# The first batch's 512-token attention starts inside the emptying steps of the second feed-forward layer

### What does this kernel compute?

```python
x = x + 0.5 * ffn(layernorm(x))     # block 1
x = x + attn(layernorm(x))          # the 512-token attention
x = x + 0.5 * ffn(layernorm(x))     # block 2

def attn(x):                        # 16 heads of 8
    q, k, v = split(x @ W_attn.T + b_attn, 3)      # to 16 heads
    q, k = q * f, k * f                            # rotary factor
    att = softmax(causal(q @ k.T / sqrt(8)))
    return (att @ v) @ W_proj.T + b_proj

def ffn(x):                         # two layers, each:
    q, k, v = split(shift(x) @ wqkv, 3)            # 8 heads of 64
    q, k = rotary_xpos(l2norm(q) * qs, l2norm(k) * ksc)
    x = x + window_attention(q, k, v) @ wo         # windows of 64
    h = layernorm(shift(x)) * lg + lb
    a, g = split(h @ w1 + b1, 2)
    return x + (a * gelu(g)) @ w2 + b2             # the MLP
```

### What does the change do?

Block 1's emptying steps get a hand-written order (`handover`) in place of the generic steps; block 2 keeps the generic ones. In `handover`, the window scores of the first step no longer stand behind the norm of the first attention batch; the additions of the finished batches to `x` are spread over three steps; q, k and v of the first batch move from the fourth step to the second, behind its window scores; and seven score units of the first attention pair stand between the parts of the last batch's MLP, whose down product goes to PSUM bank 3 instead of 5 (the units use 5 and 6). The rounds no longer wait for the last batch: that wait moves to the first transposed unit (round 4). GpSimd's memsets for the first stack move from the start of the emptying steps to the border between layers 0 and 1 (`first_slot`).

```diff
+        AHEAD = 7
...
-            def mlp(t, newest, live):
+            def mlp_gate(t, newest, live):
...
+            def mlp_value(t, newest):
...
+            def mlp_down(t, newest, live, bank):
...
-                    last = mm(PS[:, 5, :], w2_s[0:HB[m], l, m, :], u_s[0:HB[m], m, :],
+                    last = mm(PS[:, bank, :], w2_s[0:HB[m], l, m, :], u_s[0:HB[m], m, :],
...
 # TensorE
+            def first_pairs(units):
+                for u in units:
+                    s_unit(u // 5, u % 5)
+
+            def handover():
+                _, t1, t2, t3, t4 = stages(1, BATCH, 0, False)
+                scores(t2)
+                project(t4)
+                p_transposes(t3, t2, tile(1, BATCH, 0, 5))
+                pe.wait_ge(qn_done, 32)
+                pe.wait_ge(v_ready, 32)
+                slot("centre", 0)
+                qk_transposes(t1)
+                pv(t3)
+                slot("variance", 0)
+
+                _, t1, t2, t3, t4 = stages(1, BATCH, 1, False)
+                scores(t2)
+                slot("q", 0)
+                slot("k", 0)
+                slot("v", 0)
+                project(t4)
+                p_transposes(t3, t2, None)
+                pv(t3)
+
+                _, t1, t2, t3, t4 = stages(1, BATCH, 2, False)
+                project(t4)
+                p_transposes(t3, t2, None)
+                pv(t3)
+
+                _, t1, t2, t3, t4 = stages(1, BATCH, 3, False)
+                project(t4)
+                mlp_centre(t4)
+                mlp_variance(t4)
+                first_pairs(range(0, 3))
+                pe.wait_ge(lnr_done, norm_index(1, BATCH - 1) + 1)
+                mlp_gate(t4, num(t4), False)
+                first_pairs(range(3, 5))
+
+                pe.wait_ge(m_f, 2)
+                pe.wait_ge(m_vp, 1)
+                mlp_value(t4, num(t4))
+                first_pairs(range(5, AHEAD))
+
+                mlp_down(t4, num(t4), False, 3)
...
-            def drain(block_no, j):
...
-                    for what in {0: ["centre"], 1: [], 2: ["variance"], 3: ["q", "k", "v"]}[j]:
-                        slot(what, 0)
...
-            pe.wait_ge(x_ready, 8)
             for r in range(ROUNDS):
                 work = slots(r)
+                if r == LAG:
+                    pe.wait_ge(y_ready, y_after(1, BATCH - 1))
                 for kind, i in ROUND:
-                    if kind == "scores" and r < PAIRS:
+                    if kind == "scores" and r < PAIRS and 5 * r + i >= AHEAD:
                         s_unit(r, i)
...
 # VectorE, the second to fourth step (the first: row maxima, add_half(0, 0), the rest)
+                _, t1, t2, t3, t4 = stages(1, BATCH, 1, False)
+                row_max(t2, 0)
+                row_max(t2, 1)
+                slot("q", 0)
+                slot("k", 0)
+                residual(t4)
+                pt_evict(t3)
+                reciprocal(t2)
+                add_half(1, 0)
+
+                _, t1, t2, t3, t4 = stages(1, BATCH, 2, False)
+                residual(t4)
+                pt_evict(t3)
+                add_half(2, 0)
+
+                t4 = stages(1, BATCH, 3, False)[4]
+                residual(t4)
+                mlp_copy(t4)
+                dve.wait_ge(m_v, 1)
+                first_pairs(range(0, 3))
+                mlp_norm(t4)
+                first_pairs(range(3, 5))
+                mlp(t4, bank=3, beside=lambda: first_pairs(range(5, AHEAD)))
...
-                if j == 0:
-                    for b in range(3):
-                        add_half(b, block_no)
...
 # ScalarE, the second step
+                softmax(t2, range(0, 4))
+                slot("k", 0)
+                softmax(t2, range(4, 8))
+                second_part(0)
+                slot("v", 0)
+                pt_evict(t3)
+                o_evict(t3)
...
 # GpSimd
+            def first_slot():
...
+                set_slot(0)
...
+            def handover():
+                step(1, BATCH, 0, live=False)
+                first_rest(0)
+                step(1, BATCH, 1, live=False)
+                second_rest(0)
```

More of the change, by code:

```diff
@@ L672, in mlp_variance @@
                 mm(o_ps, mean, nsq[:, 0, :], start=True, stop=True).then_inc(var_done, 1)
-            def mlp(t, newest, live):
+            def mlp_gate(t, newest, live):
                 L, b, _ = t
-                q, nq, l = norm_index(L, b), 4 * L + b, L % 2
-                g_ps, a_ps = (PS[:, 3, :], PS[:, 4, :], PS[:, 7, :]), (PS[:, 2, :], PS[:, 0, :], PS[:, 1, :])
+                q, l = norm_index(L, b), L % 2
+                g_ps = (PS[:, 3, :], PS[:, 4, :], PS[:, 7, :])
                 pe.wait_ge(hn_done, q + 1)
@@ L688, in mlp @@
                        stop=True).then_inc(g_done, 1)
+            def mlp_value(t, newest):
+                l, a_ps = t[0] % 2, (PS[:, 2, :], PS[:, 0, :], PS[:, 1, :])
                 for m in range(3):
@@ L695, in mlp @@
                        stop=True).then_inc(a_done, 1)
+            def mlp_down(t, newest, live, bank):
+                L, b, _ = t
+                nq, l = 4 * L + b, L % 2
                 for evicted in (qzhi_done, qzlo_done, kt_done):
@@ L727, in step @@
                 if mlp_due:
-                    mlp(t4, num(t0 if live else t4), live)
+                    newest = num(t0 if live else t4)
+                    mlp_gate(t4, newest, live)
+                    mlp_value(t4, newest)
+                    mlp_down(t4, newest, live, 5)
             def output(b):
@@ L820, in st_unit @@
                 last.then_inc(m_st, 1)
-            def drain(block_no, j):
-                if j == 0:
-                    pe.wait_ge(qn_done, 32 * (block_no + 1))
-                    pe.wait_ge(v_ready, 32 * (block_no + 1))
-                if block_no == 0:
-                    for what in {0: ["centre"], 1: [], 2: ["variance"], 3: ["q", "k", "v"]}[j]:
-                        slot(what, 0)
-                    if j == 3:
-                        pe.wait_ge(m_f, 2)
-                        pe.wait_ge(m_vp, 1)
-                else:
[L835 to L838, removed]
+            def first_pairs(units):
+                for u in units:
+                    s_unit(u // 5, u % 5)
@@ L840, in layers, with drain @@
+            def drain(j):
+                if j == 0:
+                    pe.wait_ge(qn_done, 64)
+                    pe.wait_ge(v_ready, 64)
+                if j < 3:
+                    output(j)
+                else:
+                    pe.wait_ge(out_sb, 3)
             def layers(block_no):
@@ L857, in layers @@
                             step(L, b, j)
-                for j in range(4):
-                    drain(block_no, j)
-                    step(L, BATCH, j, live=False)
+                if block_no == 0:
+                    handover()
+                else:
+                    for j in range(4):
+                        drain(j)
+                        step(L, BATCH, j, live=False)
             def norm_centre(b, wait_x):
@@ L1130, in exp_unit, with drain @@
                       ACT.Exp).then_inc(m_exp, 1)
[L1132 to L1138, removed]
+            def handover():
+                _, t1, t2, t3, t4 = stages(1, BATCH, 0, False)
+                softmax(t2, range(0, 4))
+                softmax(t2, range(4, 8))
+                pt_evict(t3)
+                slot("centre", 0)
+                q_upper(t1)
+                k_evict(t1)
+                o_evict(t3)
+                slot("variance", 0)
+                _, t1, t2, t3, t4 = stages(1, BATCH, 1, False)
+                softmax(t2, range(0, 4))
+                slot("k", 0)
+                softmax(t2, range(4, 8))
+                second_part(0)
+                slot("v", 0)
+                pt_evict(t3)
+                o_evict(t3)
+                _, t1, t2, t3, t4 = stages(1, BATCH, 2, False)
+                pt_evict(t3)
+                o_evict(t3)
+                t4 = stages(1, BATCH, 3, False)[4]
+                mlp_squares(t4)
+                q = norm_index(1, BATCH - 1)
+                log_deviation(q, o_ps, 0)
+                inverse_deviation(q, 0)
+                mlp(t4)
+            def drain(j):
+                if j:
                     output(j - 1)
@@ L1290, in mlp_norm, with mlp @@
                 V.tensor_tensor(hn[:, :], hc[:, :], rstd[:, 0, :], ALU.mult).then_inc(hn_done, 1)
-            def mlp(t):
+            def mlp(t, bank=5, beside=None):
                 L, b, _ = t
@@ L1300, in mlp @@
                                            ALU.add, ALU.mult).then_inc(u_done, 1)
+                if beside is not None:
+                    beside()
                 dve.wait_ge(w2_done, nq + 1)
-                V.scalar_tensor_tensor(yT[0:64, b, 0:SEQ], PS[0:64, 5, :], vecs[0:64, V_B2 + l:V_B2 + l + 1],
+                V.scalar_tensor_tensor(yT[0:64, b, 0:SEQ], PS[0:64, bank, :], vecs[0:64, V_B2 + l:V_B2 + l + 1],
                                        zT[0:64, b, 0:SEQ], ALU.add, ALU.add)
```

(78 more changed lines are left out.)

### What does the profiler show before the change?

One profiled execution on the slowest core, in us unless ns is written; L12 is line 12 of the kernel. 1 busy time (PEld: TensorE's weight loads), 2 busy tenths in 40 slices (PEclk: granted clock), 3 DMA queues, 4 the chain that ended last, 5 costly groups with the idle time before them and its releaser, 6 DMA issues. The chain is left out here.

```text
span 1099.8 us, 23349 instructions
## 1 busy us (share of the span) xinstructions
PE 952.7 (87%) x8135; PEld 642.5 (58%) x8135; DVE 812.8 (74%) x1365; ACT 675.7 (61%) x1839; POOL 483.9 (44%) x483
## 2 busy tenths in 40 slices
PE   6679999989999986789989977889999999999965
PEld 4556767676676745234445533676766767676652
DVE  4788879797787964476878734887887978788752
ACT  3457667767766754235665554567777667777742
POOL 3455546354554632221433234573745436364510
PEclk8789999999999989768999998899999999999997
DMA  7001001010100100202202010010001001000110
GB/s 221 22 20 31 19 19 24 17 27 21 30 19 19 29 10 11 86 21 68 64 27 88 3 59 10 21 30 20 19 19 29 21 21 30 20 19 19 29 30 19
DMA packets 30475, 36.03 MB, mean 33 GB/s; under 512 B 5527, under 2 KB 21191, under 8 KB 30407
## 3 DMA queue, kind: packets, MB, share of 16 engines
q1 hardware_dynamic: 28935, 34.62, 12.0%
q10 hardware_dynamic: 1152, 0.52, 0.2%
q0 software_dynamic: 320, 0.01, 0.0%
HBM read 7.68 MB, written 1.05 MB: 8 GB/s over the span
## 5 line engine op out<-in xcount | busy, mean ns | idle before, releaser
L1001 ACT ACTIVATE arena<-PS,arena 128x128 f32<-128x128 f32 x512 | 180.4, 378 | 147.1 <-DVE arena L1255 146.9
L1567 POOL TENSOR_TENSOR arena<-arena,sinT 128x512 f32<-128x512 f32 x128 | 188.3, 1493 | 186.6 <-DVE arena L1212 186.6
L1586 POOL TENSOR_TENSOR arena<-arena 128x1024 f32<-128x1024 f32 x64 | 121.5, 1898 | 71.3 <-DVE arena L1263 71.3
L621 PE MATMUL PS<-arena 128*64 128x128 f32 x1024 | 129.3, 281 | 14.1 <-DVE arena L1247 12.4
L621 PEld LDWEIGHTS PS<-arena 128*64 128x64 f32 x1024 | 114.9, 141 | 44.8 <-issue 40.5
L1580 POOL TENSOR_TENSOR arena<-arena 128x256 f32<-128x256 f32 x64 | 69.5, 1086 | 147.6 <-DVE arena L1226 143.5
L623 PE MATMUL PS<-arena 128*64 128x128 f32 x1024 | 130.6, 283 | 0.0
L623 PEld LDWEIGHTS PS<-arena 128*64 128x64 f32 x1024 | 114.8, 141 | 0.0
L1001 ACT ACTIVATION_READ_ACCUMULATOR arena<-PS,arena 128x1 f32 x512 | 110.8, 216 | 0.0
L598 PE MATMUL PS<-C,arena 128*128 128x128 f32 x512 | 69.7, 280 | 36.5 <-POOL arena L1580 28.4
L579 PE MATMUL PS<-wqkv_s,h_in 128*128 128x512 f32 x192 | 90.2, 470 | 11.8 <-DVE h_in L1194 8.1
(11 more groups left out here) (154 smaller groups left out, 2098.7 us busy)
## 6 DMA issues: line engine op xcount, KB each, us to landing
arena<-arena SPq DMA_DIRECT2D x128, 128.0 KB, 2.3
arena<-nsq SPq DMA_DIRECT2D x72, 128.0 KB
arena<-in_L_ffn_wqkv_dram SPq DMA_DIRECT2D x4, 768.0 KB, 5.7
out_dram<-arena SPq DMA_DIRECT2D x4, 256.0 KB, 2.3
arena<-constants_dram SPq DMA_DIRECT2D x1, 768.0 KB, 7.2
arena<-arena SPq DMA_DIRECT2D x48, 4.0 KB, 1.9
w_s<-in_L_ffn_w_dram SPq DMA_DIRECT2D x1, 682.0 KB, 8.0
arena<-in_L_attn_x_dram ACTq DMA_DIRECT2D x8, 64.0 KB, 3.3
```

Source lines behind the costliest of these rows:

```text
L621: mm(o[0:64].rearrange("p (a c) -> p a c", a=2), qz[:, h, 0:64], split, start=False, stop=h % 4 == 3)
L1001: last = A(p_s[:, k, h, :], sc_ps[:, h * 128:(h + 1) * 128], ACT.Exp, bias=nmax[:, k, h:h + 1], accum_out=den[:, k, h:h + 1])
L1567: last = P.tensor_tensor(rs[:, 512 * c:512 * c + 512].rearrange("p (h a d) -> p h a d", h=HEADS, a=2), swapped, sinT[:, L % 2, j, c, :].re ...
L1586: P.tensor_tensor(p_s[:, k, :, :], p_s[:, k, :, :], rden[:, k, :].rearrange("p (h o) -> p h o", o=1).broadcast_to((128, HEADS, 128)), ALU. ...
```

### How long did it take before?

| | us |
|---|---|
| median of 3 runs | 1101.1 (1098.54 to 1103.89) |
| the profiled execution | 1101.54 |
| its span | 1099.8 |

### Did it help?

Change in run time: -1.2%.

The changed kernel takes 1091.39 us (median of 10 runs, 1088.06 to 1098.53) beside 1103.85 us of the kernel before in the same comparison (10 runs). The ratio is 0.9879, 95% interval 0.9854 to 0.9904: 1.2% faster, about 13 us (0.0121 x 1103.85). The profiled execution's span fell from 1099.8 to 1088.8 us.

What follows compares the result with a forecast made beforehand. Between about 404 and 460 us nothing is saturated; the order of work on a chain of short dependent steps across all engines counts. Terms -3.1 - 7 + 3 - 3 - 4.7 + 3.3 = -11.5 us; forecast 1089.5 us, range 1082 to 1097.

Steps and rivals of the forecast that it cites:

- Scores first: First emptying step: window scores ahead of the norm's centring save 4.5 us, less 1.4 for an addition ahead of the rotation.
- q, k and v in the second step: Moving them frees about 7 of 7.6 us before the last projection, but costs 3 in the second step.
- the charge of 3 us: Second emptying step: q, k and v stand ahead of the row reciprocal and ScalarE's evictions, costing 3 us.
- The wait and the units: Attention rounds: wait off TensorE's path, -3.0 us; seven score units leave the rounds, -4.7, costing the MLP +3.3.
- The lifted wait alone: Start of the rounds: the 3.0 us wait for the last batch's y and its addition leaves TensorE's path.
- The units' charge of 3.3 us: Last MLP: the seven score units delay its norm and stand between its products, costing about 3.3 us.
- The clock: TensorE's granted clock: busier TensorE may regain some, or rounds meet the low clock earlier; left at zero.
- GpSimd's memsets: Moved to where GpSimd idles for 4.02 us; claimed to cost nothing.

### Why was the prediction right, and which of its terms were not?

The forecast of 1089.5 us (11.6 under the 1101.1 of before) and its range hold the measured 1091.39, but three terms of the sum were off, in both directions. That the errors nearly cancel is luck; what the forecast had right is that the order of work on this chain decides, and where TensorE's idle stretches in it lay.

**The main cause.** The change takes idle stretches of TensorE out of the chain between the second layer's last full batch and the attention's rounds. About 8 of its 13 us come from the order of the emptying steps: with the seven score units and the old wait put back, the kernel still took 0.9927 of the time before. The largest part of that which was run by itself is the place of the first step's window scores. Put ahead of the norm's centring in the old kernel, with the additions to `x` spread over three steps and nothing else changed, they gave 0.9964 (4.0 us); put behind it again in the new kernel, they cost 5.0 us (0.9924 against 0.9879). In the traces they are worth 5.7 to 5.8 us both times. The other 5 us come from the seven units and the lifted wait together. Each by itself is worth nothing that the times can tell: 0.9923 without the units, 0.9916 with the wait, 0.9927 with neither gain, 0.9879 with both. The intervals reach 0.17 to 0.35% to each side, so the times alone do not prove that the two need each other. The traces speak for it, below.

**Scores first, forecast 4.5 us of waiting saved less 1.4 for an addition: right in kind, too small.** In the trace of that change alone the second step's scores came 5.76 us earlier, where the forecast had 3.1, and the last batch's y by the same 5.76. The forecast had set the clock at zero: with the centring first, TensorE idles 3.12 us, and what follows runs at half clock (the two mask products took 1.06 us instead of 0.59, the centring 2.05 instead of 1.10; mask products and scores together took 4.48 us in the old kernel and 2.42 with the scores first). With the scores first, the granted clock between 400 and 410 us is 1.00; before it was 0.74.

**q, k and v in the second step, forecast -7 for the fourth step and +3 charged in the second: the 7 were there, the charge was half of what it cost.** From the last product with v to the last projection, TensorE's stretch fell from 7.65 to 0.68 us, the 7 that were forecast. But from the second step's scores to the third step's product with v it took 17.58 us (417.27 to 434.85) instead of 11.20 (417.60 to 428.80): 6.4 us lost, not 3. The mis-sized term is the charge of 3 us. 4.8 of the 6.4 come ahead of the second step's product with v, and ScalarE's order made them, as its timeline in the changed kernel shows, and below it the line of the old kernel:

```profile
422.50 1.06 ACT L1161 ACTIVATE nsq<-rstd 128x1024 bf16<-128x1024 f32 x1 [0.82 <-DVE rstd L1512]
...
425.80 1.06 ACT L1171 ACTIVATE nsq<-rstd 128x1024 bf16<-128x1024 f32 x1 [0.84 <-POOL rstd L1756]
426.76 0.58 ACT L1155 ACTIVATE arena<-PS 128x512 f32<-128x512 f32 x1
427.24 0.59 ACT L1065 ACTIVATE arena<-PS 128x512 f32<-128x512 f32 x1
```

```profile
422.76 0.64 ACT L1011 ACTIVATE arena<-PS 128x512 f32<-128x512 f32 x1
```

The first copy of the split stands between the two halves of the softmax; the second, which waits for GpSimd, and v's eviction stand ahead of the eviction of the probabilities (L1065). That eviction starts at 427.24; in the old kernel it started at 422.76 (L1011), right behind the softmax. The other 1.6 us lie behind it, where the product with v and the projection ran at half clock (1.98 and 2.08 us instead of 1.15 and 1.05).

Two runs differ in this move alone, both with the units in the rounds: with q, k and v in the second step that stretch took 16.92 us, with q, k, v and the split moved back to the fourth step 11.07, so the move costs 5.9 us there. What it frees in the fourth step is 2.0 us: from the third step's product with v to the last projection 0.69 us with it, 2.64 without. The rest of the 7, about 5 us, is the earlier norm: the old kernel's q product waited 2.65 us for it, and with the norm early q, k and v followed the product with v without a wait and at full clock. So by the trace the move alone puts the last projection 3.9 us later (29.22 against 25.32 us behind the third batch's y addition, the last work ahead of the emptying steps). Clock and waits of the last MLP gave this back: the row maximum of the tenth score unit came at the same distance, 60.37 against 60.46 us, and the times, 0.9923 against 0.9906, are the same within their intervals: the move by itself is worth nothing. The early norm was not run by itself. What the early q, k and v do bring is the stack of the score units: its DMAs were issued from 423.63 instead of 438.52, and the first unit inside the MLP waited for them only 0.31 us.

**The wait and the units, forecast -3.0 for the wait, -4.7 + 3.3 for the units, -4.4 together: about right as a sum, wrong as separate terms.** Put back together, they cost about 5 us of time (0.9927 against 0.9879) and 6.7 us in the stretch to the tenth unit's maximum (64.42 against 57.71). The lifted wait alone, forecast 3.0, shortened the stretch from the last batch's y to that maximum by only 1.7 us (15.63 to 13.91): without the units, VectorE has the last y and its addition to make before it can take the first maximum, wait or no wait, and TensorE still idles 3.14 us for it. The units' charge of 3.3 us in the MLP was about right: counted from the MLP's variance product to y they cost 2.4 us with the wait in place and 3.7 without it, and they shortened the rounds by 5.1 and 8.5 us, more than the 4.7 forecast. With both changes the rounds' stretch falls to 5.39 us: TensorE goes from the down product straight to the next batch's centring, never idles long, and keeps the granted clock of 1.00 there, where it was 0.57 before and 0.64 with the wait put back. In that last run the centring and variance took 2.07 and 2.04 us instead of 1.02 and 1.10. The eight traces agree: the two kernels with the units in the MLP and no wait ran that centring in 1.02 us, the six others in 1.91 to 2.07.

**The clock, forecast zero.** It was not zero: it is a part of two gains, as above. Elsewhere it gave and took: the MLP's gate product took 5.04 us for six matmuls in the changed kernel, still almost all at half clock (5.44 before), and the third step's projection took 2.08 us instead of 1.05. Where TensorE's short waits fall differs between kernels and executions, which moves a single trace by a few us: from the third batch's y to the last MLP's variance product four kernels with the same work in the same order took 33.63 to 36.47 us. So the times of the parts are known to about 3 us each, and the sum better than its parts.

**GpSimd's memsets, forecast to cost nothing: they cost next to nothing, for another reason.** Moved to the border between the layers, they held up a VectorE instruction there by 1.27 us, and no longer hold up its like at the old place, where it had lost 1.19 us. TensorE's next product waited 0.80 us at the border, and had waited 0.71 us at the old place. The forecast looked only at GpSimd's idle time.

### What carries over to other kernels?

In a chain of short steps, look first for work of the next stage that stands ahead of the current chain and waits for another engine: one such wait costs its length, and again in the clock of what follows (here 3.1 us of idle time, 5.7 us of chain). Score work moved into another stage is paid for there (here 2.4 to 3.7 us of MLP for 5.1 to 8.5 us of rounds); it won most where the engines could run straight on behind it. A move to an earlier step should be priced on every engine's queue it enters, not on TensorE's alone.

### What did the runs show of the hardware that was not expected?

A GpSimd memset held up a tiny VectorE instruction until it ended. In the changed kernel, at the border between the layers, GpSimd's timeline and then VectorE's:

```profile
202.52 3.51 POOL L1729 MEMSET arena<- 32x4096 f32 x1
```

```profile
204.62 1.44 DVE L1287 TENSOR_SCALAR arena<-arena 128x16 f32<-128x16 f32 x1
```

That instruction, the maximum of each of 128x16 values with a constant, took 1.44 us and ended at 206.06, when the memset (202.52 + 3.51 = 206.03) was done. The same instruction of that step took 0.17 us in the kernel before, where the memset ran elsewhere, and there it was the one beside the memset (at 394.17) that took 1.36 us. All eight traces agree: 1.36 to 1.45 us beside the memset, 0.17 at the same place without it. The Trainium skill, SBUF — State Buffer, section Terms, says that VectorE and GpSimd arbitrate for one pair of SBUF ports, held for a whole instruction, and that the loser fully blocks; by that rule a short instruction pays for the rest of a long one, and the trace agrees, 1.27 us here.

TensorE at half clock behind a short wait was expected, but not that it would matter as much as the wait itself: a wait of 3.03 us put back ahead of the rounds made the stretch from the last batch's y to the tenth unit's maximum, wait included, 5.19 us longer, with the granted clock at 0.64 (between the two levels, 1.2 and 2.4 GHz) instead of 1.00. The Trainium skill, TensorE: Matmul & The Clock Gate, section What's actually happening, says that the clock granted depends on how busy TensorE has been recently; the trace agrees, the granted clock of the first rounds being 0.57 and 0.64 behind the 3.03 us of idle time and 1.00 without it.
